# Per-image 64x64 mix: two 64-row products instead of one block-diagonal 128-row product

**Profiler page.** How to read it: one execution, slowest core, us unless ns; L and a number is a source line. 1 busy time by engine, 2 the same in 40 slices (tenths; PEclk the granted TensorE clock), 3 DMA queues, 4 the chain that set the end, 5 groups by cost and what they waited for, 6 DMA issues and landing times.

```text
span 1356.0 us, 24375 instructions
## 1 busy us (share of the span) xinstructions
PE 1321.9 (97%) x8880; PEld 846.0 (62%) x8881; DVE 720.2 (53%) x1159; ACT 398.2 (29%) x459; POOL 157.8 (12%) x113
## 2 busy tenths in 40 slices
PE   6997999999999999999999999999999999999998
PEld 6873544444444555555544888844888844888843
DVE  6685555211455557888763455581455581455521
ACT  4565334101111258888620121120121120122100
POOL 4100000001011000000000123310222310232210
PEclk9998999999999999999999999999999999999999
DMA  9895899929997759999775543364543355544354
GB/s 311 280 373 202 289 398 407 263 83 260 275 279 197 215 195 323 358 357 360 228 273 184 209 153 129 141 231 171 195 162 145 120 228 186 179 162 162 129 201 148
DMA packets 166275, 310.68 MB, mean 229 GB/s; under 512 B 91042, under 2 KB 123106, under 8 KB 158338
## 3 DMA queue, kind: packets, MB, share of 16 engines
q1 hardware_dynamic: 147506, 242.77, 54.4%
q10 hardware_dynamic: 14352, 44.03, 8.8%
q0 software_dynamic: 4352, 23.01, 4.8%
HBM read 220.78 MB, written 68.03 MB: 213 GB/s over the span
## 4 chain that ended last, share of the span: by engine, by line
PE 79%; DMA 8%; DVE 4%; issue 4%; ACT 3%; POOL 1%; ACTq 1%; DVEq 0%; POOLq 0%; SPq 0%
PE pair L1003 27%; PE pair L1040 18%; PE pair L876 13%; PE pair L932 11%; DMA region_q<-in_L_cond_weight 5%; PE pair L791 5%; PE pair L922 2%; PE pair L690 2%; DMA region_q<-in_L_ffn_weight 2%; DVE region_q L1417 2%; DMA region_w<-in_L_ffn_w_gate 1%; ACT region_q L1072 1%; PE pair L755 1%; PE pair L798 1%; DMA w1s_scratch<-region_q 1%
## 5 line engine op out<-in xcount | busy, mean ns | idle before, releaser
L1003 PE MATMUL pair<-act_t,region_q 128*128 128x256 f16 x3696 | 404.0, 273 | 0.0
L1003 PEld LDWEIGHTS pair<-act_t,region_q 128*128 128x128 f16 x3696 | 361.7, 98 | 42.5
L1040 PE MATMUL pair<-region_q,region_w 128*128 128x512 f16 x1232 | 267.1, 379 | 0.3
L1040 PEld LDWEIGHTS pair<-region_q,region_w 128*128 128x128 f16 x1232 | 120.2, 98 | 146.1 <-POOL region_w L675 1.8
L675 POOL TENSOR_TENSOR region_w<-region_q,region_w 128x1792 f32 (+1 forms) x33 | 118.4, 3587 | 522.0 <-ACT region_w L1319 522.0
L876 PE MATMUL pair<-region_w,act_t 128*128 x816 | 178.9, 379 | 0.0
L791 PE MATMUL pair<-region_w,act_t 128*128 128x512 f16 x768 | 170.6, 379 | 0.0
L932 PE MATMUL pair<-act_t,region_q 128*128 128x512 f16 x704 | 155.5, 379 | 0.0
L876 PEld LDWEIGHTS pair<-region_w,act_t 128*128 x816 | 79.8, 98 | 92.6
L1325 ACT ACTIVATE region_q<-pair 128x512 f32<-128x512 f32 x33 | 19.7, 597 | 398.6 <-PE pair L1003 398.6
L791 PEld LDWEIGHTS pair<-region_w,act_t 128*128 (+1 forms) x768 | 75.1, 98 | 86.7 <-DVE region_q L1656 0.2
(11 more groups left out here) (191 smaller groups left out, 1011.5 us busy)
## 6 DMA issues: line engine op xcount, KB each, us to landing
region_q<-wa_scratch SPq DMA_DIRECT2D x33, 1792.0 KB, 7.4
region_q<-wb_scratch SPq DMA_DIRECT2D x28, 1408.0 KB, 6.1
region_q<-in_L_cond_weight SPq DMA_DIRECT2D x40, 512.0 KB, 9.8
w1s_scratch<-region_q ACTq DMA_DIRECT2D x40, 512.0 KB, 6.9
wa_scratch<-region_q SPq DMA_DIRECT2D x22, 896.0 KB, 6.4
wb_scratch<-region_q SPq DMA_DIRECT2D x11, 896.0 KB, 4.2
region_q<-in_L_ffn_w_gate SPq DMA_DIRECT2D x19, 512.0 KB, 5.7
region_q<-in_L_ffn_w_up SPq DMA_DIRECT2D x19, 512.0 KB, 6.6
```

The source lines that it names most:

```text
L1003: mm = pe.matmul(bank(s_bank, b)[:, (1 - h) * HALF:(2 - h) * HALF], ring_a[s][:, h, o_a, k], moving[a], start=(opens and h == 1 and k == 0 ...
L1040: mm = pe.matmul(bank(s_bank, b), iop[:, a, p, o_a, tp * P:(tp + 1) * P], ring_b[r][:, p], start=(opens and p == 0 and a == 0), stop=(not ...
```

**Timings so far.**

| | before |
|---|---|
| three timed runs, median | 1358.02 us |
| profiled execution, its own time | 1357.98 us |
| its span in the profile | 1356.0 us |
| TensorE busy (PE) | 1321.9 us, 97% of the span |
| VectorE, ScalarE, GpSimd busy | 720.2, 398.2, 157.8 us |
| mix products (L755) on the chain that ended last | 1% of the span |

**Computes.**

```python
# x: (32, 64, 1024) f32: 32 images of 64 rows; weights: (16, 64, 64) f32; condition: 32 ids
W = weights[condition]
y = jnp.einsum('bct,bcd->bdt', x, W)             # the mix: a 64x64 product for each image
h = y @ gw1.T + gb1                              # gates: norm, relu, top 2 of 8 experts
x = x + (y @ weight.T + lora(y, gates))          # layer 0
x = x + bitlinear_ffn(x @ w1[adapter_ids].T)     # layer 1, three 1024x2752 quantized products
```

**Modification.** The zero-filled 128x128 matrices become `cond_w_t`, 64 columns for each tile: the matrix of the tile's first image in partitions 0 to 63, that of the second in partitions 64 to 127. Each of the eight products becomes two: 64 rows of the chunk are stationary (128 columns), and 64 columns are moving. The first image's result goes to the first bank of the pair, the second image's to the second, and each is read there as one contiguous 512-column block. `y_done` is raised twice a tile, so its waits are doubled. GpSimd's memset of the zero blocks goes, and with it ScalarE's wait for it.

```diff
-        cond_bd = view(region_w, 32, [NT, P], F32)
+        cond_w_t = view(region_w, 32, [NT, SEQ], F32)
...
+        def mix_half(t, h):
+
+            return pair[MIX_PAIR[t]][:, h * H:(h + 1) * H].rearrange("p (k c) -> p k c", k=KC)
...
-                wait_if(sp, y_done, t - NMIX + 1)
+                wait_if(sp, y_done, 2 * (t - NMIX + 1))
...
-            pool.memset(cond_bd, 0.0).then_inc(consts_ready, 1)
...
-                        pool.dma_start(at(cond_bd[h * SEQ:(h + 1) * SEQ], 8 * i + c + s)[:, h * SEQ:(h + 1) * SEQ],
+                        pool.dma_start(cond_w_t[h * SEQ:(h + 1) * SEQ, 8 * i + c + s],
...
                 for k in range(KC):
-                    mm = pe.matmul(pair[s][:, k * P:(k + 1) * P], mix_nat[slot][:, k * P:(k + 1) * P],
-                                   at(cond_bd, t), start=True, stop=True)
-                mm.then_inc(y_done, 1)
+                    for h in range(2):
+                        rows = slice(h * SEQ, (h + 1) * SEQ)
+                        mm = pe.matmul(pair[s][:, h * H + k * SEQ:h * H + (k + 1) * SEQ],
+                                       mix_nat[slot][rows, k * P:(k + 1) * P],
+                                       cond_w_t[rows, t, :], start=True, stop=True)
+                        if k == KC - 1:
+                            mm.then_inc(y_done, 1)
...
-            act.wait_ge(consts_ready, 6)
...
-                act.wait_ge(y_done, t + 1)
+                act.wait_ge(y_done, 2 * t + 2)
                 for h, dst in enumerate(halves_at(act_t[:, 0], p0, p1)):
-                    ins = high(dst, ps8[MIX_PAIR[t]][:, :, h * SEQ:(h + 1) * SEQ], ACT_SCALE)
+                    ins = high(dst, mix_half(t, h), ACT_SCALE)
...
-                    ins = low(lo[h], ps8[MIX_PAIR[t]][:, :, h * SEQ:(h + 1) * SEQ], ACT_SCALE, hi[h])
+                    ins = low(lo[h], mix_half(t, h), ACT_SCALE, hi[h])
```

More of the change, by code:

```diff
@@ L475, in _ @@
             for t in range(2):
-                sp.wait_ge(y_done, NT)
+                sp.wait_ge(y_done, 2 * NT)
                 load_pair(x_nat[t], x_loaded[t], t)
@@ L631, in load_cond @@
                     for h in range(2):
-                        pool.dma_start(at(cond_bd[h * SEQ:(h + 1) * SEQ], 8 * i + c + s)[:, h * SEQ:(h + 1) * SEQ],
+                        pool.dma_start(cond_w_t[h * SEQ:(h + 1) * SEQ, 8 * i + c + s],
                                        cond_rows[ds(cond[2 * s + h] * SEQ, SEQ), :]).then_inc(cond_loaded[c + s], 16)
             pool.wait_ge(cond_ids_loaded, 16)
-            pool.wait_ge(consts_ready, 8)
+            pool.wait_ge(consts_ready, 7)
             for i in range(2):
@@ L722, in turn_factors @@
                 mm.then_inc(factors_turned, 1)
-            pe.wait_ge(consts_ready, 8)
+            pe.wait_ge(consts_ready, 7)
             pe.wait_ge(index_sorted, 1)
@@ L886, in linear_t @@
                 transpose8(pair[2], z_nat[s], ident).then_inc(z_transposed, 1)
-            pe.wait_ge(consts_ready, 9)
+            pe.wait_ge(consts_ready, 8)
             def layer1(i):
@@ L1083, in _ @@
             cond = fields(act, F_COND, 4, 15)
-            act.wait_ge(consts_ready, 6)
             for t in range(2):
                 for h in range(2):
-                    act.dma_start(cond_bd[h * SEQ:(h + 1) * SEQ, t, h * SEQ:(h + 1) * SEQ],
+                    act.dma_start(cond_w_t[h * SEQ:(h + 1) * SEQ, t],
                                   cond_rows[ds(cond[2 * t + h] * SEQ, SEQ), :]).then_inc(cond_first[t], 16)
```

**Forecast.** TensorE was taken to pace the mix stage, then eviction if row groups overlap: nine tiles plus tail in 15.8 instead of 20.9 us, 5 us won, 4 counted on. Forecast 1354 us, range 1347 to 1361.

**After the run.** New time over old: 1.0175, so slower.

| | before | after |
|---|---|---|
| median of the runs compared | 1357.44 us | 1380.47 us (1379.78 to 1383.46, 4 runs) |
| ratio, with its 95% interval | | 1.0175 [1.0155, 1.0195] |
| profiled execution, its own time | 1357.98 us | 1381.06 us |
| its span | 1356.0 us | 1379.2 us |
| start of the gate products | 58.58 us | 82.06 us |

The kernel became 23 us slower. All of it arises in the mix stage: the gate products begin 23.5 us later, the span ends 23.2 us later.

A forecast was written before the change was run, and what follows sets the result against it.

The forecast's parts named there:

- What sets the pace: Mix stage: TensorE sets the pace at 1.85 us a tile; with overlap, eviction of at least 1.29 us would instead.
- The size of the weight load: Mix records: 128-column loads judged by the nearest loads, 65 to 71 ns apart; 1.1 us a tile if row groups overlap.
- 5 us to win: Nine mix tiles up to the gate products: 15.8 instead of 20.9 us, perhaps 6 us with the tiles ahead.
- nothing won: Mix tiles if the row groups take turns: 32 records of some 65 ns, 2.1 us a tile.
- The overlap of the row groups: Mix products in different row groups run concurrently, 1.1 us a tile; likely but not certain to be full.
- The way to slower: Mix records keep 116 ns spacing without overlap: 3.7 us a tile, 17 us over nine to ten tiles, 1375 us.
- What arrives at the end: Kernel end: not all of the 5 us won arrives, as DMA is at 0.99 from 76 to 100 us; 4 us counted on.

**Why the prediction was wrong.**

The prediction was 1354 us in a range of 1347 to 1361, and 0.11 for slower by over 0.5%. The measured median is 1380.47 us against 1357.44 us, 1.7% slower.

The cause of the loss is TensorE's clock: the changed kernel runs its whole mix stage at the lower of two levels, half rate, up to 82.20 us. Unchanged transposes show it (3.67 us for 16, before 1.91 us). With products that raise the clock put ahead of two of the tiles, the changed tiles run at 7.36 us for four, the old ones with the same additions at 7.31 us. And where the clock of the kernel before was low for 3.4 us, a record of its mix (one of the two that the trace has of each f32 product) took 213.4 ns instead of 111.7, as long as the pair of 64-row records after the change, 213 ns. So at the same clock, either one, the change is neutral in a run of tiles, and the 23 us are the clock's. (Among the weight transposes it costs 0.3 us a tile even at the high clock, 2.96 against 2.66 us with eight transposes; only four tiles stand there.) The parts add up within a few tenths: 16 tiles at 1.63 us more each (3.41 against 1.78 us from tile to tile) are 26.1 us, the six groups of eight weight transposes are 5.7 us longer (1.89 against 0.90 us each between the tiles, 3.67 against 1.91 us for the last two), less about 7.0 us of waits for transfers and VectorE that the kernel before had in the stage, less 1.6 us for two tiles that there, too, had run partly at the low level. That is 23.2 us, and the first tile began 0.2 us later; the gate products began 23.5 us later.

Point by point:

- **What sets the pace.** The prediction took TensorE for the limit of the stage; that held. Evictions of 1.09 and 1.29 us a tile were to become the limit, at 1.45 us a tile, a figure that it took from no row. They stayed at 1.08 and 1.29 us and never became it, as TensorE needs more than that for a tile at either clock.
- **The size of the weight load.** It took a 128-column load at 65 to 71 ns from loads of 32 rows, and from it 1.1 us a tile if the row groups overlap. This term was mis-sized. With 128 rows and half the moving columns a record took 111.6 ns at the high clock, just as long as with all columns. A pair of overlapping 64-row records takes as long (112 ns with the clock raised), so that a tile needs 1.84 us. Halving the moving columns frees nothing, and the overlap only pays for the second load. Even at full clock there was no 5 us to win; "nothing won", which the prediction gave for row groups that take turns, would have been the outcome with row groups that overlap.
- **The overlap of the row groups.** It was called likely, and it is there: at the low clock a pair of 64-row records came each 213 ns, and one 128-row record with the same columns each 213.3 ns. The two records of a pair start 7 ns apart in one part of the mix and 67 ns apart in another. The Trainium skill, "TensorE: Matmul & The Clock Gate", Part 3, "The mechanism", says that matmuls in different row groups run at the same time; the trace agrees, with these starts.
- **The clock.** It was not a term at all. The prediction carried the high clock of the kernel before over to a stage whose products it changed. This is the step that failed: the stage ran at half that clock up to 82.20 us, and this alone makes the sign.
- **The way to slower.** The prediction named 116 ns a record with no overlap, 3.7 us a tile, 1375 us. The records did come at 107 to 110 ns and the time is close, but that is luck, as the reason is another: overlapping pairs at half the clock. Nor did the 116 ns that it took from the transposes of the adapter factors tell what a 64-row load costs: sixteen of them take 2.10 us at the high clock and 2.15 us at the low one, while 64-row records in two row groups took 56 and 107 ns each.
- **What arrives at the end.** It let 4 of 5 us through. Here the whole delay of 23.5 us arrived, 23.2 us at the end of the span.

Left open: why the clock stays low in this stream. Few rows are not needed for it: products of all 128 rows with 64 moving columns also ran from 51.85 us to the transposes at 113.34 us without a gap and at the low level. But that stream did see the clock rise once, at 30.36 us, 1.4 us into a tile behind eight weight transposes. The 64-row products kept the clock where added products had raised it, through six tiles and through nine. They did not raise it themselves: in the changed kernel, and again with products added only at its very start, no rise came in the 66 us from the first tile to the transposes behind the last. What in the stream decides this, no run shows. Nor is it settled why the kernel before rose at 9.86 us: with added products ahead of two of its tiles the same first instructions did not raise it there, and the first entry is a rise at 18.95 us, during those products.

**What to carry to other kernels.**

Before dividing a product, ask which of its halves sets the pace: where the weight load takes as long as the stream, fewer moving columns free nothing, and more loads have to be paid for. Ask also whether the new stream will still get the clock; time unchanged instructions in the stage to see it (here the transposes), as a granted clock of 1.00 ahead of the first recorded change says nothing. A busy share of 100% is no sign of a fast engine: after the change TensorE was busier in this stage than before, and half as fast.

**What the runs showed of the hardware.**

- A record with a 128-column f32 load over 128 rows takes 111.6 ns at the high clock and 213.3 ns at the low one, with 64 moving columns; with 128 moving columns 111.7 ns at the high one. The Trainium skill, "TensorE: Matmul & The Clock Gate", "LDWEIGHTS (loading the stationary operand)", gives columns / 1.2 in ns for a load; 128 columns are by this an estimate of 107 ns. That is near the measured spacing at the high level and half of it at the low one.
- Two 64-row records in two row groups, each with its own 128-column f32 load and 64 moving columns, take 112 ns together at the high clock and 213 ns at the low one, as long as one record of 128 rows.
- Sixteen f32 transposes of the adapter factors (64 rows, 64 moving columns) take as long at the low clock, 2.15 us, as at the high one, 2.10 us. Not all work of TensorE follows its clock, and unchanged work that is to tell the clock has to be chosen with that in mind.
- TensorE can be busy for 60 us and more at half the clock. In the kernel before, with 128 moving columns to a load, the clock fell at 26.92 us, after a pause of 3.69 us, and was back at 30.34 us, in the mix:

```profile
24.00:27.00 3.00, 1.16 (x10) 1.16 (x11) 0.83 (x2) 0.03 (x1) 1.57 (x4) 0.99 1.04 374
27.00:30.00 3.00, 3.00 (x16) 3.00 (x15) 1.23 (x1) 1.00 (x1) 0.85 (x2) 0.50 1.04 395
30.00:34.00 4.00, 3.05 (x26) 2.89 (x25) 1.29 (x2) 3.62 (x3) 1.72 (x4) 0.96 1.04 391
```

- A pause of 1.8 us behind 64-row products was followed by a fall of the clock; the same pause behind 128-row products was not. That is one execution of each.
